# Row dispatch for five of eight turns and paired second products in a mixture-of-experts layer

## What was changed

In the diff the first three turns keep the one-hot gather. GpSimd also scatters every token's row, 24 indirect DMAs of 128 rows, to `x_rows` in HBM by expert and slot. For the last five turns SyncE loads 512 rows of it at a time into `xg`, and TensorE turns them with four transposes (`turn_inputs`). `up` and `down` handle two experts at once; in `down` the matmuls of the two alternate, one in the array's first 64 columns, the other in the last 64. ScalarE's loop has one turn in its body in place of four. SyncE's loads go by pairs and wait for all row scatters before the third turn's weights. The gates' chain on VectorE moves behind the third turn, their transposes ahead of the last turn, and the sum of the second bias into it.

```diff
@@ -421,6 +421,7 @@
         b1_banks = [ps_out[:], ps_proj[:]]
 
         ANSWERS = MOE_K * N
+        x_rows = nc.dram_tensor("x_rows", (SLOTS, D), F32, kind="Internal").ap()
         row_of = nc.dram_tensor("row_of", (SLOTS, 1), I32, kind="Internal").ap()
         y_rows = nc.dram_tensor("y_rows", (ANSWERS, D), F32, kind="Internal").ap()
         w1_2 = sb("w1_2", [P, RING, MOE_F])
...
@@ -450,7 +455,10 @@
         PAIRS = RING // 2
         TURNS = MOE_E // RING
         xgT = shifted[:, 0:2 * PAIRS, :].rearrange("p (h q) c -> p h q c", h=2)
-        hidden2 = shifted[:, 2 * PAIRS:3 * PAIRS, :].rearrange("p (s n) (r c) -> p s (n r) c", s=2, c=MOE_C)
+        xg = arena[:, 5632:6144].rearrange("p (q d) -> p q d", q=PAIRS)
+        hidden2 = shifted[:, 2 * PAIRS:4 * PAIRS, :].rearrange("p (s a n) (r c) -> p s a (n r) c", s=2, a=2, c=MOE_C)
+        b2_banks = [ps_out[:], ps_proj[:]]
+        FIRST_TURNS = 3
         CR2 = 2
         zero_ready, zeroed = sem("zero_ready"), sem("zeroed")
         consts2_ready = sem("consts2_ready")
...
@@ -535,14 +543,27 @@
                 sp.dma_start(w2_2[:, s, :, :],
                              ins["w2_l2"][e].rearrange("(c p) d -> p c d", p=P)).then_inc(w2_loaded[s], 16)
 
+            def load_xg(turn):
+
+                sp.dma_start(xg, x_rows[bass.ds(turn * (PAIRS * P), PAIRS * P), :].rearrange(
+                    "(q p) d -> p q d", p=P)).then_inc(xg_loaded, 16)
+
             def experts2():
-                def step(turn):
-                    for s in range(RING):
-                        sp.wait_ge(down2, RING * turn + (CR2 + s + 1))
-                        load_expert2(RING * turn + (RING + s), s)
-
-                with sp.Fori(0, TURNS - 1) as i:
-                    step(i)
+                def step(turn, more):
+                    for q in range(PAIRS):
+                        sp.wait_ge(down2, PAIRS * turn + (CR2 + q + 1))
+                        load_expert2(RING * turn + (RING + 2 * q), 2 * q)
+                        load_expert2(RING * turn + (RING + 2 * q + 1), 2 * q + 1)
+                        if q == 2 and more:
+                            sp.wait_ge(xg_made, turn + 2)
+                            load_xg(turn + 2)
+
+                step(0, False)
+                sp.wait_ge(x_scattered, 16 * MOE_K * B)
+                step(1, True)
+                with sp.Fori(2, TURNS - 2) as i:
+                    step(i, True)
+                step(TURNS - 2, False)
                 sp.wait_ge(y_scattered, 16 * (MOE_E // 2))
                 for k in range(MOE_K):
                     sp.dma_start(y_back[:, k * B:(k + 1) * B, :],
@@ -551,6 +572,7 @@
             sp.wait_ge(zero_ready, 1)
             sp.dma_start(y_rows.rearrange("(p r) d -> p (r d)", p=P),
                          work[:, 0:24, :].rearrange("p h s -> p (h s)")).then_inc(zeroed, 16)
+            sp.dma_start(x_rows.rearrange("(p r) d -> p (r d)", p=P), work[:].rearrange("p h s -> p (h s)")).then_inc(zeroed, 16)
             sp.wait_ge(consts2_ready, 7)
             sp.dma_start(row_of.rearrange("(p q) one -> p (q one)", p=P), row_none[:]).then_inc(rows_cleared, 16)
             sp.dma_start(gate_row[:], ins["gate_row"].partition_broadcast(P)).then_inc(ld_gate_row, 16)
@@ -804,7 +826,7 @@
             pool.memset(ones_b[:], 1.0).then_inc(consts2_ready, 1)
             pool.iota(iota64[:], pattern=[[1, MOE_E]], base=0, channel_multiplier=0,
                       allow_small_or_imprecise_dtypes=True).then_inc(consts2_ready, 1)
-            pool.iota(slot_base[:], pattern=[[1, MOE_E // 2], [MOE_C * MOE_E // 2, 2]], base=0, channel_multiplier=0,
+            pool.iota(slot_base[:], pattern=[[MOE_C, MOE_E]], base=0, channel_multiplier=0,
                       allow_small_or_imprecise_dtypes=True).then_inc(consts2_ready, 1)
             pool.iota(row_id[:], pattern=[[P, MOE_K * B]], base=0, channel_multiplier=1).then_inc(consts2_ready, 1)
             pool.iota(row_none[:], pattern=[[0, MOE_E // 2]], base=ANSWERS, channel_multiplier=0).then_inc(consts2_ready, 1)
@@ -815,13 +837,23 @@
                 pool.sem_inc(s, CR2)
 
             def experts2():
+                for b in range(B):
+                    wait(pool, x_stored, 7, b)
                 pool.wait_ge(slots_ready, 1)
+                pool.wait_ge(zeroed, 32)
+                for k in range(MOE_K):
+                    for b in range(B):
+                        j = k * B + b
+
+                        pool.indirect_dma_start(out=x_rows, out_offset=bass.IndirectOffsetOnAxis(ap=slot_u[:, j:j + 1], axis=0),
+                                                in_=x_all[:, b, :], in_offset=None, bounds_check=SLOTS - 1,
+                                                oob_is_err=False).then_inc(x_scattered, 16)
                 pool.wait_ge(rows_cleared, 16)
+                pool.wait_ge(slots_ready, 2)
                 for j in range(MOE_K * B):
-                    pool.indirect_dma_start(out=row_of, out_offset=bass.IndirectOffsetOnAxis(ap=slot_u[:, j:j + 1], axis=0),
+                    pool.indirect_dma_start(out=row_of, out_offset=bass.IndirectOffsetOnAxis(ap=slot2_u[:, j:j + 1], axis=0),
                                             in_=row_id[:, j:j + 1], in_offset=None, bounds_check=SLOTS - 1,
                                             oob_is_err=False).then_inc(scattered, 16)
-                pool.wait_ge(zeroed, 16)
                 pool.wait_ge(scattered, 16 * MOE_K * B)
                 pool.dma_start(row_sb[:], row_of.rearrange("(p q) one -> p (q one)", p=P)).then_inc(row_loaded, 16)
                 pool.wait_ge(row_loaded, 16)
...
@@ -1113,25 +1145,30 @@
             def experts2():
                 act.wait_ge(route2_step, 5)
                 act.activation(gates3[:, 0, :, :], gates3[:, 0, :, :], ACT.Exp).then_inc(exp2_ready, 1)
+                act.wait_ge(xg_made, 1)
+                act.activation(xgT[:, 0, :, :], ps_turn[:, 0, :].rearrange("p (q c) -> p q c", q=PAIRS),
+                               ACT.Copy).then_inc(xgT_copied, 1)
+
                 def step(turn):
-                    for s in range(RING):
-                        act.wait_ge(up2, RING * turn + (s + 1))
-                        act.wait_ge(down2, RING * turn + (CR2 + s - 1))
+                    for q in range(PAIRS):
+                        act.wait_ge(up2, PAIRS * turn + (q + 1))
+                        act.wait_ge(down2, PAIRS * turn + (CR2 + q - 1))
                         act.nop(nofuse=True)
-                        for f in range(FC):
-                            last = act.activation(hidden2[:, s % 2, f, :], ps_scores[:, s % 2, f * MOE_C:(f + 1) * MOE_C],
-                                                  ACT.Gelu,
-                                                  bias=cols[:, bass.ds(turn * (RING * FC) + (COL_AT["L2f.b1"][0] + s * FC + f), 1)])
+                        for a in range(2):
+                            for f in range(FC):
+                                last = act.activation(hidden2[:, q % 2, a, f, :],
+                                                      ps_scores[:, q % 2, (a * FC + f) * MOE_C:(a * FC + f + 1) * MOE_C], ACT.Gelu,
+                                                      bias=cols[:, bass.ds(turn * (RING * FC) + (COL_AT["L2f.b1"][0] + (2 * q + a) * FC + f), 1)])
                         last.then_inc(gelu2, 1)
 
-                with act.Fori(0, TURNS // 4) as i:
-                    for n in range(4):
-                        step(4 * i + n)
+                with act.Fori(0, TURNS - 1) as i:
+                    step(i)
                 for n in range(2):
                     act.wait_ge(gates2_turned, n + 1)
                     act.activation(gatesT[:, 4 * n:4 * n + 4, :],
-                                   ps_turn[0:MOE_E, n, :].rearrange("e (b t) -> e b t", b=4),
+                                   b2_banks[n][0:MOE_E, :].rearrange("e (b t) -> e b t", b=4),
                                    ACT.Copy).then_inc(gates2_copied, 1)
+                step(TURNS - 1)
             for L in range(LAST + 1):
                 if L == 1:
                     act.wait_ge(ld_rest, N_REST)
@@ -1666,36 +1703,38 @@
                     one_hot(0, b)
 
                 table = logits2
-                dve.scalar_tensor_tensor(table, queue, float(MOE_E // 2), spread(slot_base[:], 1, B), ALU.mult, ALU.add)
+                dve.tensor_tensor(table, queue, spread(slot_base[:], 1, B), ALU.add)
                 link(dve.tensor_scalar(early3[:, 0, :, :], queue, float(MOE_C), 2.0 * SLOTS, ALU.is_ge, ALU.mult))
                 link(dve.tensor_tensor(table, table, early3[:, 0, :, :], ALU.add))
-                copy_xgT(0, 0)
                 for k in range(MOE_K):
                     last = dve.tensor_tensor(early3[:, k, :, :], chose3[:, k, :, :], table, ALU.mult)
                 link(last)
                 link(dve.tensor_reduce(slotf[:], early3, AX.X, ALU.add))
```

(144 more changed lines are left out.)

## What the kernel has to compute

```python
logits = xf @ gate_w + gate_b
top_l, top_i = jax.lax.top_k(logits, 3)
gates = jax.nn.softmax(top_l, axis=-1)
fe = top_i.reshape(-1)
fg = gates.reshape(-1)
tok = jnp.repeat(jnp.arange(T), 3)
oh = jax.nn.one_hot(fe, 64, dtype=jnp.int32)
pos = (jnp.cumsum(oh, axis=0) * oh).sum(-1) - 1
valid = pos < 64
buf = jnp.zeros((64, 64, 128), x.dtype).at[fe, pos].set(xf[tok], mode='drop')
h = jax.nn.gelu(jnp.einsum('ecd,edh->ech', buf, w1) + b1[:, None, :], approximate=False)
y = jnp.einsum('ech,ehd->ecd', h, w2) + b2[:, None, :]
rows = y[fe, jnp.minimum(pos, 63)] * (fg * valid.astype(x.dtype))[:, None]
out = jnp.zeros_like(xf).at[tok].add(rows)
```

## Baseline

| what | before |
| --- | --- |
| median of 3 runs | 1285.39 us (1274.8 to 1285.66) |
| the profiled execution's own time | 1285.69 us |
| span of its trace | 1284.0 us |
| mean granted clock of TensorE | 0.812 |
| TensorE matmul busy | 945.1 us, 74% |
| VectorE busy | 791.8 us, 62% |
| ScalarE busy | 359.3 us, 28% |
| GpSimd busy | 351.5 us, 27% |
| moved by DMA | 52.45 MB, mean 41 GB/s |

### Its profile

The page is one execution under the profiler, slowest core; times in us unless marked ns, Lnnn a source line. Parts: engine busy times, 40 slices in busy tenths (PEclk is TensorE's granted clock), DMA queues, the critical chain, the costliest instruction groups (busy, mean ns, idle before and its releaser), DMA issues. The chain is left out here.

```text
span 1284.0 us, 20755 instructions
## 1 busy us (share of the span) xinstructions
PE 945.1 (74%) x7202; PEld 642.1 (50%) x7202; DVE 791.8 (62%) x2041; ACT 359.3 (28%) x825; POOL 351.5 (27%) x517
## 2 busy tenths in 40 slices
PE   4569989993445446777859999599999937139964
PEld 3336666771334333544526666367767733116653
DVE  2636738876999974776567777633223156868912
ACT  1113324432564532221013333023323312013310
POOL 4222211212242323556112332155112110022410
PEclk9999979996676666766779999689989966558955
DMA  8600001100000000000000000037546420000000
GB/s 293 199 1 1 2 1 50 33 17 0 1 2 1 1 1 1 1 1 1 1 0 2 2 2 3 1 101 201 173 140 189 139 53 0 0 1 2 2 1 17
DMA packets 63544, 52.45 MB, mean 41 GB/s; under 512 B 5903, under 2 KB 53050, under 8 KB 63202
## 3 DMA queue, kind: packets, MB, share of 16 engines
q1 hardware_dynamic: 61634, 50.36, 13.2%
q0 software_dynamic: 1824, 0.96, 0.3%
HBM read 48.25 MB, written 4.22 MB: 41 GB/s over the span
## 5 line engine op out<-in xcount | busy, mean ns | idle before, releaser
L1688 DVE COPY arena<-ps_scores 128x128 f32 (+1 forms) x32 | 9.3, 291 | 142.2 <-PE ps_scores L2415 142.2
L622 POOL TENSOR_SCALAR moments<-moments 128x1 f32<-128x1 f32 x56 | 15.0, 268 | 295.8 <-DVE moments L1212 295.2
L1122 ACT ACTIVATE shifted<-ps_scores,cols_sb 128x64 f32<-128x64 f32 x256 | 59.1, 316 | 127.9 <-PE ps_scores L2406 127.8
L995 ACT ACTIVATE probsT<-ps_turn 128x1024 f32<-128x1024 f32 x64 | 65.4, 1022 | 85.4 <-PE ps_turn L2136 85.4
L1964 PE MATMUL ps_turn<-identf,shifted 128*128 128x128 f32 x136 | 34.5, 425 | 72.9 <-DVE shifted L1376 72.1
L2125 PE MATMUL ps_scores<-arena,qT_slot 32*128 32x512 f32 x256 | 78.4, 691 | 0.0
L2415 PE MATMUL ps_scores<-w,shifted 128*64 128x128 f32 x512 | 72.6, 287 | 7.1 <-ACT shifted L1122 7.1
L1249 DVE RECIPROCAL recip_z<-ps_out 128x128 f32<-128x128 f32 x40 | 38.2, 955 | 64.2 <-PE ps_out L2153 55.4
L2406 PEld LDWEIGHTS ps_scores<-shifted,w 128*128 128x128 f32 x512 | 65.7, 196 | 20.6 <-issue 18.9
L2136 PE MATMUL ps_turn<-identf,shifted 128*128 128x128 f32 x512 | 73.6, 289 | 2.7 <-DVE shifted L1243 2.7
L1232 DVE TENSOR_REDUCE score_max<-ps_scores 128x8 f32<-128x1024 f32 x48 | 57.8, 1205 | 25.8 <-PE ps_scores L2125 25.8
(11 more groups left out here) (426 smaller groups left out, 2234.5 us busy)
## 6 DMA issues: line engine op xcount, KB each, us to landing
w<-in_w_l SPq DMA_DIRECT2D x144, 256.0 KB, 3.0
mats_sb<-in_mats SPq DMA_DIRECT2D x1, 3137.5 KB, 15.5
y_rows<-work SPq DMA_DIRECT2D x1, 1536.0 KB, 8.1
arena<-y_rows SPq DMA_DIRECT2D x3, 512.0 KB, 5.5
xT_all<-in_xT SPq DMA_DIRECT2D x1, 512.0 KB
x_all<-in_x SPq DMA_DIRECT2D x1, 512.0 KB
ctxT_all<-in_ctxT SPq DMA_DIRECT2D x1, 512.0 KB, 6.3
arena<-in_mask_each SPq DMA_DIRECT2D x1, 512.0 KB, 12.9
```

Of the source, the lines that this page charges most:

```text
L995: act.activation(probsT[:, 8 * p:8 * p + 8, :], ps_turn[:].rearrange("p n (h q) -> p (n h) q", h=4), ACT.Exp, scale=c.scale).then_inc(prob ...
L1122: last = act.activation(hidden2[:, s % 2, f, :], ps_scores[:, s % 2, f * MOE_C:(f + 1) * MOE_C], ACT.Gelu, bias=cols[:, bass.ds(turn * (RI ...
```

## Measured

The kernel now needs 3.8% less time.

The kernel takes 1238.16 us at the median of 17 runs (1228.21 to 1278.65) against 1284.6 us (1270.07 to 1286.08) before; the ratio is 0.9623, with a 95% interval of 0.9588 to 0.9658. The execution profiled with the result took 1278.65 us, with TensorE's clock at 0.50 from 875 us to the end of the turns; it and seven others of the 17, of 1244.26 us and more, are left out of the ratio, and the lines of after come from another execution of the same kernel, of 1235.97 us.

A forecast was written before the change was run, and what follows sets the result against it. TensorE was taken to set the pace of the ninth layer's eight turns. Savings of 3 x 3 + 5 x 6 - 5 = 34 us, plus 14 for half-clock stretches and stalls, gave 48 us off: 1237 us, range 1217 to 1258.

The forecast's parts named there:

- Gathers out of five turns: Ninth layer: in five turns gathers of 7.3 us each give way to four transposes under 1 us, 32 us saved.
- Overlap of column tiles: Second products of a pair, alternating in two column tiles, fall from 2.0 to about 1.0 us: 32 us over 32 pairs.
- A turn of 13 us is not reached: Late turns: about 13 us of TensorE work, but weight loads need 14.5 us of DMA, about 15.5 with rows.
- 17 us for a late turn, 20 for an early one: Ninth layer's turns after the change: 17 us for late turns and 20 us for the first three.
- Another 14 us for half-clock stretches and stalls: A further 14 us saved, as fewer matmuls shorten TensorE's half-clock stretches and stalls.
- Slower if the tiles do not overlap and the waits hold TensorE at half clock: Case of a slower kernel: late turns of 31 us, near 1325 us in all; chance of slower 0.02.
- The scatters hold the third turn's weights: Before the third turn, 24 row scatters at 1.27 us hold its weights back, costing about 5 us.

## Afterwards

### Why the prediction was right in its sum, and where its steps were not

**The main cause.** TensorE set the pace of the ninth layer's eight turns, and both halves of the change took work from it. At full clock a turn fell from 23.9 us to 20.3 by handling two experts at once, whose second products run side by side in two column tiles (1.02 us a pair in place of some 2.0), and to 14.2 where four transposes of scattered rows replaced the eight gathers. With the gathers kept in all eight turns the kernel took 1249.85 us, against 1276.6 for the kernel before in the same comparison; with the row dispatch as well it took 0.9623 of the time before (0.9588 to 0.9658), 1238.16 us at the median. The prediction was 1237 us.

**Gathers out of five turns, 32 us forecast: right at full clock.** 20.3 less 14.2 is 6.1 us a turn, 31 us in five. Between the two kernels' times about 18 us of it (0.9764 less 0.9623, of 1277) is left; the profiled execution shows where 13.6 went: its third turn took 21.7 us and not 13.9, its fifth 19.8 and not 14.1, nearly all of it for TensorE's clock at half. The prediction took the last five turns for the ones that lose their gathers. As a turn's inputs are made in the turn before, it is the third to the seventh; the eighth had none before either, and took 20.0 us.

**Overlap of column tiles, 32 us forecast: right in cause and size.** The prediction let the second products of a pair fall from 2.0 us to about 1.0, as two column tiles would work at the same time. (The eight matmuls that it compared with attention's eight are eight records, four float32 matmuls, on both sides, so the comparison stands.) From the first of them to the next product it is 1.02 us, and two experts took some 2.0 before; the pairs brought 3.6 us a turn, 29 us in eight. What it missed is that the tiles overlap without alternation as well. With the two experts' products one after the other in the program, sixteen matmul records took 1.58 us, with alternation 1.09: the second expert's begin 0.49 us behind the first's and run beside the rest of them. So the order is worth 0.49 us a pair, at most 16 us in 32 pairs, and at the end it brought nothing: in program order the kernel took 1229.56 us, ratio 0.9622 (0.9567 to 0.9676), the same as with alternation. The turns without it last 15.4 us, all at full clock in the execution profiled, while those with it last 14.2 or, when the clock falls, 20 to 22. The Trainium skill, page "TensorEngine Tiling (Array Packing)", section "When to Use Tiling", advises two column tiles for a stationary operand of 64 columns, and its section "Theoretical Speedup" puts the gain at up to 2 times; here it is about 2 times for the pair (some 2.0 us to 1.02), and 1.45 times (1.58 to 1.09) for the order alone.

**A turn of 13 us is not reached, for a floor of 14.5 to 15.5 us by DMA: nearly right, but not what TensorE waited for.** A busy share of 0.64 at 184 GB/s was scaled up to 288 GB/s. The fast turns lasted 14.1 to 14.7 us and carried 296 to 328 GB/s at a share of 1.01 to 1.09, so DMA had no time left; yet in the whole stage TensorE waited 1.5 us for weights for certain, and 0.6 more probably. What the 13 us of matmul work lacked was mainly another thing, 1.2 us a turn for VectorE's copy of the next rows, which the prediction didn't see. How much shorter a turn could be before the weights hold it was not tried.

**17 us for a late turn, 20 for an early one: right as means, by another mix.** The last five turns took 82.9 us (85 forecast), the first three 61.4 (60). But no late turn lasted 17: they were 14.7, 19.8, 14.1, 14.3, and 20.0 with the sum of the second bias in the last. Turns of 14 in place of 17 and the falls of the clock, which had been forecast for ScalarE's table load in each turn, offset each other: that the sum came out is luck in part. The table load itself cost TensorE 0.3 to 0.4 us a turn where the clock stayed up.

**Another 14 us for half-clock stretches and stalls that fewer matmuls would shorten: no row gave the term, and what it names did not happen.** The forecast counted eight turns of 23 us before, 184 us; they took 195, most of them 23.9 us at full clock, one 26.0 and one 29.7 with the clock down in each for a while. That makes up 11 us of the 14. But falls of the clock cost more after the change than before, 13.6 us against at most 8 (26.0 and 29.7 less 23.9 each), so that the term came out near is luck.

**Slower if the tiles do not overlap and the waits hold TensorE at half clock, 31 us a late turn: the half clock came, but the tiles did overlap.** In the execution of 1278.65 us the clock stayed at half through the late turns, and they took 24.1 us each, not 31, as the tiles overlap at half clock too.

**The scatters hold the third turn's weights, 5 us: the place was right, the price was the clock.** TensorE waited 1.54 us for these weights; the clock fell to half there, and the turn cost 7.9 us more than the 13.85 it took when the loads were not held back. With these loads not held back, and nothing else altered, the kernel took 1227.09 us (1224.58 to 1244.08), a ratio of 0.9586 (0.9515 to 0.9656), which is not clearly apart from the change's own.

**The clock as the thing that gave back.** Where one matmul of 512 columns was added to each pair, the clock stayed at 1.00 through four turns of 16.1 us, and six runs lay between 1228.21 and 1239.58 us, where 17 of the changed kernel lay between 1228.21 and 1278.65, although each turn did 1.9 us more work. Whether the length of that matmul or the waits that it filled kept the clock up was not told apart. The Trainium skill, page "TensorE: Matmul & The Clock Gate", section "HAM oscillation — how this bites in real kernels", tells of waits for operands between short bursts of matmuls that put the clock down again and again. The trace agrees in part: the clock fell after the wait for weights of 1.54 us, and after two of six waits of about 1.2 us for VectorE's copy; the other four passed without a fall. With the second products in program order seven such waits passed, all without one.

### What to carry to other kernels

Price a cut in TensorE's work at full clock and again with its clock at half: here alternating column tiles saved 0.49 us a pair and ended at the time that the kernel has without them. Before a run is read as one without overlap, look at the starts of the instructions: a program order without alternation left half of its gain here. Test the halves of a change apart, even if the sum comes out as forecast; turns shorter than forecast and falls of the clock offset each other here. Put a wait for new data at the load that needs it, and not ahead of loads that don't.

### What was not expected of the hardware

- Matmuls of two experts in different column tiles overlap even if all of one expert's come first in the program: sixteen records took 1.58 us, the second eight starting 0.49 us behind the first, where eight of one expert alone took 1.09 us. It is so in all 32 pairs.
- The same 132 matmul records took 14.2 us and 19.8 us in neighbouring turns of one execution, with the clock at 1.00 in the one and 0.66 on average in the other. What brings it back was not settled: the added 512-column matmuls went with a steady clock, but without them it also came back, at 896 us and at 930 us. In another execution of the same kernel it did not, and stayed at 0.50 from 875 us to the end of the turns, with TensorE busy 23.8 of every 25 us.
